# A list of units in five stages, counting products after the second layer's, and units' halves sent one by one

**Trace summary.** The page is one execution under the profiler, slowest core; times in us unless marked ns, Lnnn a source line. Parts: engine busy times, 40 slices in busy tenths (PEclk is TensorE's granted clock), DMA queues, the critical chain, the costliest instruction groups (busy, mean ns, idle before and its releaser), DMA issues.

```text
span 930.9 us, 28085 instructions
## 1 busy us (share of the span) xinstructions
PE 836.9 (90%) x10526; PEld 638.9 (69%) x10527; DVE 624.3 (67%) x1389; ACT 498.1 (54%) x985; POOL 214.9 (23%) x179
## 2 busy tenths in 40 slices
PE   6999999995999988599689998999898999999993
PEld 5888888884444433244378886776566888888883
DVE  5677777787645999799866646566834656656562
ACT  4566666655444999588655536566532233233330
POOL 1000000000000000000000002755571456866665
PEclk9999999998999999799799999999999999999998
DMA  7416101020000000000024446346327857877773
GB/s 179 101 24 135 44 19 23 19 42 13 1 0 1 1 0 0 0 1 0 1 48 124 113 128 175 108 117 198 115 81 173 107 83 107 121 103 103 98 98 46
DMA packets 122065, 66.32 MB, mean 71 GB/s; under 512 B 90866, under 2 KB 115845, under 8 KB 121991
## 3 DMA queue, kind: packets, MB, share of 16 engines
q1 hardware_dynamic: 106094, 42.01, 22.1%
q0 software_dynamic: 15856, 23.27, 13.2%
q10 hardware_dynamic: 40, 0.01, 0.0%
HBM read 19.20 MB, written 28.27 MB: 51 GB/s over the span
## 4 chain that ended last, share of the span: by engine, by line
PE 54%; DVE 24%; issue 7%; ACT 7%; DMA 3%; POOL 2%; POOLq 1%; SPq 1%; ACTq 0%; DVEq 0%
PE ps L679 12%; PE ps L908 7%; PE ps L925 7%; PE ps L602 7%; DVE maxes L1434 6%; PE ps L705 5%; PE ps L799 4%; PE ps L785 3%; DVE big L1454 3%; PE ps L721 3%; PE ps L741 2%; POOL out L549 2%; ACT big L981 2%; DVE big L1311 2%; DVE cstate L1308 2%
## 5 line engine op out<-in xcount | busy, mean ns | idle before, releaser
L549 POOL DMA_INDIRECT out<-tmp,wt_l x78 | 125.1, 1604 | 96.3 <-issue 65.0
L1207 ACT ACTIVATE tmp<-ps,b_t 128x256 f32<-128x256 f32 x156 | 65.4, 470 | 145.3 <-PE ps L908 145.3
L503 POOL MEMSET wt_l<- 128x532 f16 x1 | 0.5, 541 | 554.1 <-PE ps L705 554.1
L679 PE MATMUL ps<-xh,wt_h 128*128 (+1 forms) x288 | 111.9, 388 | 16.5 <-DVE maxes L1434 9.5
L602 PE MATMUL ps<-big 128*128 128x64 f16 x3072 | 102.1, 194 | 16.1 <-DVE big L1316 15.1
L602 PEld LDWEIGHTS ps<-big 128*128 128x128 f16 x3072 | 95.2, 98 | 25.6 <-DVE big L1316 24.3
L908 PE MATMUL ps<-big 128*128 128x256 f16 x936 | 108.8, 273 | 3.9 <-issue 3.3
L679 PE MATMUL ps<-xh,wt_l 128*128 (+1 forms) x288 | 111.5, 387 | 0.0
L679 PE MATMUL ps<-xl,wt_h 128*128 (+1 forms) x288 | 111.3, 386 | 0.0
L1434 DVE TENSOR_REDUCE maxes<-big (+1 forms) x72 | 87.3, 1215 | 32.2 <-ACT big L1056 28.7
L925 PE MATMUL ps<-big 128*128 x936 | 108.4, 273 | 0.0
(11 more groups left out here) (249 smaller groups left out, 1606.6 us busy)
## 6 DMA issues: line engine op xcount, KB each, us to landing
tmp<-in_L_ffn_rw SPq DMA_DIRECT2D x16, 512.0 KB, 4.1
out<-xn SPq DMA_DIRECT2D x16, 256.0 KB, 4.0
rows<-wt_l POOLq DMA_DIRECT2D x1, 1862.0 KB, 10.0
xn<-in_x SPq DMA_DIRECT2D x2, 768.0 KB, 7.7
out<-tmp,wt_l POOLq DMA_INDIRECT x78
big<-in_L_cond_Wx SPq DMA_DIRECT2D x1, 1024.0 KB, 6.1
big<-in_L_cond_Wh SPq DMA_DIRECT2D x1, 1024.0 KB, 8.7
xn<-in_x SPq DMA_DIRECT2D x2, 512.0 KB, 5.8
```

Of the source, the lines that this page charges most:

```text
L549: pool.indirect_dma_start(out[:, :], bass.IndirectOffsetOnAxis(dst_i[:, at:at + 1], 0), yr[u][:, h * D:(h + 1) * D], None, bounds_check=T ...
L679: mm = pe.matmul(o, w[:, piece, k * P:(k + 1) * P], r[x][:, k, :, :], start=n == 0, stop=n == 5)
L1207: ins = act.activation(hfr[u % 2][:, ht * UROWS:(ht + 1) * UROWS], ps[:, 2 * (u % 2) + b, (ht % 2) * UROWS:(ht % 2 + 1) * UROWS], ACT.Gelu ...
```

**Old kernel.**

- time, median of 3: 934.16 us (932.59 to 935.69)
- profiled execution: 932.63 us, span 930.9 us
- TensorE busy: 836.9 us, 90%
- VectorE busy: 624.3 us, 67%
- ScalarE busy: 498.1 us, 54%
- GpSimd busy: 214.9 us, 23%
- granted TensorE clock, mean: 0.973

**Task.**

```python
x = x + _L0_ffn_ref(_L0_cond_ref(x, cond_1024, ...), w_gate, w_up, w_down)   # LSTM, then a quantized gated block
# second layer, on hidden = the tanh recurrence of x:
router_probs = softmax(flat @ router_w + router_b)
topk_probs, topk_idx = jax.lax.top_k(router_probs, 2)
weights = zeros.at[arange(T)[:, None], topk_idx].add(topk_probs)
shared_out = gelu(flat @ sw1 + sb1) @ sw2 + sb2
expert_out = gelu(flat @ rw1[e] + rb1[e]) @ rw2[e] + rb2[e]
x = x + shared_out + einsum('ted,te->td', expert_out, weights)
```

**Modification.** Four edits. The list of units is worked out in stages 18, 19, 21, 22 and 23 instead of 18 to 21, its twelve longest steps parted in two functions, with the same operations. `hidden_down` comes ahead of the counting products and row transposes of its stage. The first block of the first pass waits for each half of its input by itself. In the units, the down products run half after half, each half into a PSUM bank of its own; VectorE scales and reports each half by itself, and GpSimd reads the unit's register and waits for earlier experts before it waits for the half it sends.

```diff
-TABLE_AT = (18, 19, 20, 21)
+TABLE_AT = (18, 19, 21, 22, 23)
...
             def refill(g, u):
-                sp.wait_ge(u_dst, RING * g + u - RING + 1)
+                sp.wait_ge(u_y, RING * g + u - RING + 1)
...
                     i = RING * g + u
-                    pool.wait_ge(u_y, i + 1)
-                    pool.wait_ge(u_dst, i + 1)
                     first = pool.value_load(unit_i[0:1, 2, ds(i, 1)], min_val=0, max_val=UNITS)
                     for s in range(RING):
                         pool.wait_ge(u_out[s], (first + (RING - 1 - s)) // RING * (16 * HALVES) + OUT0)
-                    pool.sem_inc(result_go, 1)
+                    pool.wait_ge(u_dst, i + 1)
                     for h in range(HALVES):
                         at = HALVES * u + h
+                        pool.wait_ge(u_y if h else u_half, i + 1)
+                        pool.sem_inc(result_go, 1)
                         pool.indirect_dma_start(out[:, :], ...
...
                 def chunk(cc, first):
-                    if chunk_ready is not None:
+                    if chunk_ready is not None and not first:
                         pe.wait_ge(chunk_ready, 2 * cc + 2)
...
                             o = ps[:, 2 * (it % 3) + half, :]
+                            if chunk_ready is not None and first and it == 0:
+                                pe.wait_ge(chunk_ready, half + 1)
...
                     router(BATCH_AT.index(m))
+                if m >= LAG:
+                    hidden_down(m - LAG)
                 if m - 1 in BATCH_AT:
...
                     row_turn(2 * b + 1, 1)
-                if m >= LAG:
-                    hidden_down(m - LAG)
                 if t + 1 < T:
...
-                for ht in range(HT):
-                    for hp, wp in ((0, 0), (0, 1), (1, 0)):
-                        for h in range(HALVES):
+                for h, done in enumerate((u_down_a, u_down)):
+                    for ht in range(HT):
+                        for hp, wp in ((0, 0), (0, 1), (1, 0)):
                             at = hp * H + ht * UROWS + h * P
-                            mm = pe.matmul(ps[:, 6 + u % 2, h * D:(h + 1) * D], h1r[u % 2][:, at:at + P],
+                            mm = pe.matmul(ps[:, 4 + 2 * (u % 2) + h, 0:D], h1r[u % 2][:, at:at + P],
                                            big16[:, ds(e * EXP + 2048 + wp * 1024 + ht * D, D)],
-                                           start=n == 0, stop=n >= 11 * HALVES, skip_group_check=True)
+                                           start=n % 12 == 0, stop=n % 12 == 11, skip_group_check=True)
                             n += 1
-                mm.then_inc(u_down, 1)
+                    mm.then_inc(done, 1)
...
                 if m == TABLE_AT[3]:
+                    table_which()
+                if m == TABLE_AT[4]:
                     table_units()
...
                 e = dve.value_load(unit_i[0:1, 0, ds(i, 1)], min_val=0, max_val=E)
-                dve.wait_ge(u_down, i + 1)
                 dve.wait_ge(u_load[u], 16 * g + 16)
                 if not (isinstance(g, int) and g == 0):
                     dve.wait_ge(u_out[u], 16 * HALVES * g + OUT0)
-                for h in range(HALVES):
-                    ins = dve.tensor_scalar(yr[u][:, h * D:(h + 1) * D], ps[:, 6 + u % 2, h * D:(h + 1) * D],
-                                            tail32[:, u, h, ds(e, 1)], None, ALU.mult)
-                ins.then_inc(u_y, 1)
                 dve.tensor_tensor(dst_i[:, HALVES * u:HALVES * (u + 1)],
                                   ...
+                for h, done, made in ((0, u_down_a, u_half), (1, u_down, u_y)):
+                    dve.wait_ge(done, i + 1)
+                    dve.tensor_scalar(yr[u][:, h * D:(h + 1) * D], ps[:, 4 + 2 * (u % 2) + h, 0:D],
+                                      tail32[:, u, h, ds(e, 1)], None, ALU.mult).then_inc(made, 1)
```

More of the change, by code:

```diff
@@ L259, in mixed_layers @@
         prep_v = sem("prep_v")
+        u_half, u_down_a = sem("u_half"), sem("u_down_a")
         h_hi = sem("h_hi")
@@ L1701, in table_experts, with table_which @@
                                       first.unsqueeze(1).broadcast_to([P, UNITS, E]), ALU.is_ge))
+            def table_which():
                 row(dve.tensor_tensor(begun, begun, reached, ALU.subtract))
@@ L1706, in table_experts, with table_units @@
                 row(dve.tensor_scalar(unit_f[:, 0, :], unit_f[:, 0, :], -1.0, float(E), ALU.mult, ALU.add))
+            def table_units():
                 row(dve.tensor_tensor(reached, reached, till.unsqueeze(1).broadcast_to([P, UNITS, E]), ALU.mult))
                 row(dve.tensor_reduce(unit_f[:, 1, :], reached, AX.X, ALU.add))
-            def table_units():
                 row(dve.tensor_copy(unit_i[:, 0, :], unit_f[:, 0, :]))
```

**After the run.** Faster: a run takes 0.54% less time than it did.

The kernel takes 929.42 us (median of 6 runs, 928.08 to 931.73) where the one before took 934.73 us beside it (932.59 to 937.36): ratio 0.9946, interval 0.9925 to 0.9967, about 5 us faster (here and below a difference from the kernel before is the ratio's share of its time). The profiled execution took 929.08 us, its span is 927.3 us. TensorE was busy 838.4 us (before 836.9), VectorE 626.4, GpSimd 217.7, at a mean granted clock of 0.972: nothing of the work became cheaper.

What follows compares the result with a forecast made beforehand. The prediction took the first units to be bound by their loads and TensorE's end in the units to stay. From 934.2 us it subtracted 1.0 (second layer's products) and 2.2 (GpSimd's tail), giving 931.0 us, range 928.0 to 934.3.

Steps and rivals of the forecast that it cites:

- Spreading the list: Stages ahead of the routed units: they may end earlier, but first units wait for loads, so savings become idle time: zero.
- The loads' start: Hand-over to the units: GpSimd's scatters, with transposing loads after them, follow the routing, not the list; no gain counted.
- The second layer's products ahead of the counting ones: In the recurrence: these products fill TensorE's waits there, worth at most 1.5 us; taken at 1.0 us.
- The first block by halves: First pass: TensorE starts earlier, but later blocks wait for ScalarE to free their banks: zero.
- The units' tail: End of the units: each GpSimd scatter 2.0 to 2.5 us earlier down to the last; taken at 2.2 us.
- The way to slower: Before unit 0: longer idle lowers TensorE's clock, about 2.8 us; with tail gain lost, about 937 us; slower chance 0.10.

Runs made afterwards that it cites:

- list and units: Whole change without the second layer's products moved ahead of the counting ones and without the first block by halves, against the kernel before: 930.26 us, ratio 0.9961.

**Why the prediction was right in its total, though its step on the list failed.**

The main cause of the gain is where VectorE's list of units stands. In stage 23 of the loop ahead of the units, TensorE waits for VectorE's update of the shared expert's sums; with the list spread, the list's last part runs behind that update, and the wait falls from 3.61 to 1.98 us. The list spread alone makes the kernel 3.4 us faster (931.14 us against 934.3, ratio 0.9964, 0.9951 to 0.9977). With only the last part put back ahead of the update, in stage 22, the whole change waits 4.27 us there and is left with a ratio of 0.9972 (0.9957 to 0.9987; 932.64 us). That is what sending the units' halves one by one, the second cause, gives alone: 931.70 us against 934.3, 0.9972 (0.9961 to 0.9983), or 2.6 us. The intervals of the two causes overlap, so which is larger is told by the medians only.

The prediction said 931.0 us, 3.2 us less, from two terms, 1.0 and 2.2 us, and two edits counted as zero. The time came out at 929.42, about 5 us less. Eight kernels were traced: before, the whole change, and six that hold a part of it or move the list.

- **Spreading the list: counted zero, wrong.** The step that failed is the reading that the first units wait for their loads, so that stages that end earlier only add idle time. It rested on the 0.70 us of idle time before unit 1. That gap is no load: it is 0.70 to 0.77 us in the six kernels where it shows, while unit 1's first product there starts 5.0 to 7.7 us after its load was issued. Unit 0 starts 2.39 to 2.40 us after the start of VectorE's last update of the sums in all kernels but one, while its distance from the first load runs from 4.8 to 7.4 us. In the whole change the profile names the load as what ended this wait, because by its times the load lands (700.23 + 4.48) after that update has ended (702.84 + 1.29). Unit 0 starts another 0.53 us later, though, and only 0.13 us after the landing in the kernel with the list one stage later still, where the load does hold it up. So the units began with the end of the stages, and what the stages gained came through: from VectorE's choice of experts for the last batch to unit 0 57.2 us before and 54.9 after.
- **The loads' start: taken as independent of the list, wrong too.** The prediction had GpSimd's scatters, and the loads behind them, follow the routing alone. The first load was issued 50.96 to 51.61 us after the last choice in the three kernels with the list in stages 18 to 21, and 49.31 to 50.28 us in the five with it spread. The loads need about 4.5 us to land and do bind, but only 0.4 us further on than the whole change goes (unit 0 starts 5.01 us after the first load there, and 4.60 us at the least). With the first load as late as before they would have bound a little: an estimate, 50.96 + 4.60 is 55.6 us, more than the 54.9. With the list one stage later still, the stages ended 3.5 us sooner, TensorE stood idle for 5.65 us until the load had landed, and the time was 930.69 us.
- **The second layer's products ahead of the counting ones: taken at 1.0 us, about right.** The step was that a wait that is filled is time saved. Of the two waits for a choice in the recurrence, 0.77 and 0.70 us, the first was: from batch 1's choice to batch 2's it takes 27.65 to 27.66 us in the four kernels with the order of before and 26.78 in the four with the new one. The second was not, as the products wait 1.0 us themselves there: the next stretch, to the last batch's choice, went from 34.18 to 34.31 us. That leaves some 0.7 us. Behind the last batch the wait fell from 1.8 to 0.5 us, but VectorE's list sets the next wait in any case. Together with the first block by halves the edit measured 0.9989 (0.9976 to 1.0002), about 1.0 us, which the times alone do not tell from nothing.
- **The first block by halves: zero, right.** Its first product starts 2.0 us earlier (227.98 instead of 229.96, of which 0.97 us is a shift from before it), and TensorE then waits 1.47 us instead of 0.28 for ScalarE to free a bank. That wait ends 15.3 to 15.6 us after the last product of the maxima ahead of it in all eight kernels, with the edit and without.
- **The units' tail: 2.2 us, right in place and nearly in size.** The stretch from TensorE's last product to GpSimd's last scatter is 6.18 us in all three kernels with the units of before and 4.22 to 4.23 us in all five that send halves: 1.95 us. The end is a chain: unit 37's first scatter starts 3.3 us after unit 36's second before, which the profile puts down to that DMA, and 3.4 us after it now, where the profile names a step of VectorE; then four scatters start 1.84 us apart. Unit 36 goes out earlier against TensorE's last product, and the rest follows. How much of this is the waits taken ahead, and how much the half sent alone, was not tried apart.
- **The way to slower** that the prediction named, a longer idle time that lowers TensorE's clock before unit 0, did not occur in the whole change: the wait there is 2.22 us as before. It did in the kernel with the list one stage later: after 5.65 us without a product the granted clock was 0.55, near the lower of its two levels (1.2 and 2.4 GHz), and 48 products took 7.69 us, where two groups of 24 take 2 x 2.62 us later on. With the list alone it was 0.78 after a wait of 2.21 us, and the first 48 products took 6.80 us. The Trainium skill, "TensorE: Matmul & The Clock Gate", Part 1, says that the throttled state is the default and activity releases it; the trace agrees, with this 0.55.

That the total came out within range was in part luck: the list's edit, counted zero, by the medians held more than any other, and the range, which reached 3 us below the forecast, had room for it. The size of the list's share is not settled to a microsecond. The profiled executions place 1.4 us of it in the stages (list alone, the slowest execution of nine) to 3.1 us (list and units, the fastest of seven), and the clock makes that difference. The list and the halves, 3.4 and 2.6 us alone, measured 3.6 us together (930.26 us, ratio 0.9961), with intervals of 1.0 to 1.6 us either way. The traced executions of before and after differ by 3.6 us only, of which 0.97 us arose where no edit acts.

**What to carry to other kernels.**

When a long serial piece of work shares an in-order engine with short steps that others wait for, ask which step stands behind it, and move the piece behind that step; parting or delaying it counts only as far as it crosses that step. Before a stage's gain is written off because a later transfer "binds", compare two distances, from the transfer's issue and from the other releaser: the one that stays the same over several kernels is the gate, whatever releaser the profile names. Where one engine's results are sent by another, try the register reads and old waits ahead of the wait for the result: here, together with the halves sent one by one, that shortened the tail by 1.95 us.

**What was not expected of the hardware.**

After the same wait of 1.96 us in stage 23, the granted clock over the 8 us around it was 0.79 with the list alone and 1.00 with list and units, and the stretch from the last batch's choice to the last update of the sums took 53.38 and 51.71 us, though the two kernels have the same code there: with the same gap the stretch came out 1.7 us longer in one execution than in the other.

GpSimd's 32 scatters from superchunk 6 to the last filler row took 41.7 to 42.4 us from first to last start in the three kernels with the list in stages 18 to 21, and 40.1 to 41.1 us in the five with it spread. The first load is issued 3.3 to 3.4 us after the last of them in all eight kernels, so it comes earlier with the list spread. Why the list's place should matter to the scatters was not tried. The Trainium skill, "SBUF — State Buffer", section "SBUF: two separate sides", says that the SBUF port pair shared by VectorE and GpSimd is an exclusive lock, held for a whole instruction by whichever of a GpSimd operation and certain VectorE operations (a 2-port mode, or two SBUF inputs against a GpSimd read) starts first; no run here shows whether that is the reason.
